# K's last group before the second pair, unread products in a gap, and half of A's gathers issued later, in a fused convolution and gated network

### What is the reference?

```python
def conv(u, length, log_dt, C, log_A_real, A_imag, D):     # u: 32 x 64 x 1024
    mask = arange(1024) < length[:, None]
    u_m = u * mask[:, None, :]
    A = -exp(log_A_real) + 1j * A_imag                     # 64 heads x 64 modes
    dtA = A * exp(log_dt)[:, None]
    Cs = C * (exp(dtA) - 1) / A
    K = 2 * einsum('hn,hnl->hl', Cs, exp(dtA[:, :, None] * arange(1024))).real
    y = irfft(rfft(u_m, n=2048) * rfft(K, n=2048), n=2048)[..., :1024]   # causal convolution
    return (y + u_m * D[:, None]) * mask[:, None, :]

def network(x, idx):                                       # F = 2752, 16 adapters of rank 16
    def lora(base, inp, A, B):
        return base + 0.5 * einsum('bor,bnr->bno', B[idx], einsum('bri,bni->bnr', A[idx], inp))
    gate = lora(x @ W_gate.T, x, A_gate, B_gate)
    up   = lora(x @ W_up.T,   x, A_up,   B_up)
    act = silu(gate) * up
    return lora(act @ W_down.T, act, A_down, B_down)

x = x + conv(x, ...)
x = x + network(x, idx)
```

### Which lines change?

K's last group (heads 8 to 15) is computed by TensorE ahead of pair 1 (heads 2 and 3), no longer inside it, with six products that nobody reads ahead of it and three behind; its tables, its output and its store move forward in the lists of VectorE and ScalarE, and the store is issued by ScalarE. Of A's 16 gathers, the first eight go one with each Toeplitz tile; the last eight wait until weight pieces have been used, two for each piece. A's products move one weight piece later, and A's second half is split behind piece 10. The sixth tile's split goes ahead of a weight piece's and of x's first part.

```diff
@@ -80,10 +80,13 @@
 SPLIT_PARTS = [(slice(0, 4), slice(0, C)), (slice(4, 6), slice(0, C)), (slice(6, 7), slice(0, C)),
                (slice(7, 8), slice(0, AHEAD)), (slice(7, 8), slice(AHEAD, C))]
-K_LAST_AT = (1, 3)
+FILL = [6, 3]
 MAGNITUDES_BEFORE = 12
-GATHERED_WITH = CB // PAIRS
+GATHERED_WITH = BG // PAIRS
+GATHERED_BEHIND = 2
 XP = 4
 X_PARTS = PAIRS // XP
 TW = L + HALF
@@ -127,9 +130,10 @@
     return TILES[PIECES[i][1]][2] if PIECES[i][0] == "down" and not doubled(PIECES[i][1]) else P
-A_AT = ("gu", 1, 2)
-TURNED_AT = ("gu", 1, 3)
-MASK_AFTER, SPLIT_AFTER = SLOTS + 3, SLOTS + 4
+A_AT = ("gu", 1, 3)
+TURNED_AT = ("gu", 1, 4)
+MASK_AFTER, SPLIT_AFTER = SLOTS + 4, SLOTS + 5
+A_REST_AFTER = SLOTS
 def gathered(i):
@@ -494,9 +498,6 @@
             sp.dma_start(xt[:, :, :, :, :], xt_d).then_inc(s_xt, 16)
             sp.wait_ge(s_zst, 16)
             for g in range(NG):
-                if g == EARLY:
-                    sp.wait_ge(s_ksb, g + 1)
-                    sp.dma_start(*k_rows(g)).then_inc(s_kst[g], 16)
                 sp.wait_ge(s_kst[g], 16)
                 for pair in range(GROUPS[g].start // 2, GROUPS[g].stop // 2):
                     toeplitz(pair)
@@ -578,12 +579,16 @@
             after()
             for c in range(C):
                 G.tensor_scalar(mask[:, c, :], lenf[:, :], cst[:, CPOS + c:CPOS + c + 1], None, ALU.is_gt).then_inc(s_mask, 1)
-            for b in range(CB):
+            for b in range(BG):
                 if b % GATHERED_WITH == 0:
                     pool.wait_ge(s_tthi, b // GATHERED_WITH + 2)
-                gather(agraw[:, b, :], agu_d, aoff[:, b:b + 1], s_ag[b // BG])
+                gather(agraw[:, b, :], agu_d, aoff[:, b:b + 1], s_ag[0])
             for tb in range(TB):
                 gather(raw0[tb][:, :], bg0_d, boff[:, tb, 0:1], s_first)
+            for b in range(BG, CB):
+                if b % GATHERED_BEHIND == 0:
+                    pool.wait_ge(s_used, (b - BG) // GATHERED_BEHIND + 1)
+                gather(agraw[:, b, :], agu_d, aoff[:, b:b + 1], s_ag[1])
             for i in range(SLOTS, NP):
                 if gathered(i):
                     load(i)
@@ -629,6 +634,10 @@
                           (d, q, i) == (C - 1, 1, 1))
             for n in range(PAIRS):
+                if n == 1:
+                    warm_up(FILL[0])
+                    k_group(EARLY)
+                    warm_up(FILL[1])
                 pe.wait_ge(s_xslo, 2 * (n // XP) + 2)
                 pe.wait_ge(s_ttlo, n + 2 if n else 1)
                 if n >= 6:
@@ -636,8 +645,6 @@
                 for d in range(C):
                     if (n, d) == (0, TCUT_LAG):
                         pe.wait_ge(s_ttlo, 2)
-                    if (n, d) == K_LAST_AT:
-                        k_group(EARLY)
                     for q in range(2):
                         for i in range(2):
                             last = conv(n, d, q, i)
@@ -883,13 +890,13 @@
             for h in range(GROUPS[1].stop, MAGNITUDES_BEFORE):
                 magnitudes(h)
             store_k(1)
-            for cols in TPARTS:
-                tt_hi(0, cols)
+            tt_hi(0, TPARTS[0])
             for h in range(MAGNITUDES_BEFORE, CH):
                 magnitudes(h)
+            tt_hi(0, TPARTS[1])
             sine(EARLY)
+            cosine_and_second_digit(EARLY)
             tt_hi(1)
-            cosine_and_second_digit(EARLY)
             def piece_hi(i):
                 slot = i % SLOTS
@@ -933,6 +940,7 @@
             piece_hi(0)
+            store_k(EARLY)
             tt_hi(2)
             piece_hi(1)
             xs_hi(1, slice(0, 1))
@@ -942,8 +950,8 @@
             tt_hi(4)
             piece_hi(3)
             tt_hi(5)
+            tt_hi(6)
             x_hi(0)
-            tt_hi(6)
             piece_hi(4)
             tt_hi(7)
             piece_hi(5)
@@ -959,10 +967,11 @@
             act.wait_ge(s_first, 16 * TB)
             for tb in range(TB):
                 copy(hi0[tb][:, :], raw0[tb][:, :]).then_inc(s_firsthi, 1)
-            a_hi(1)
             for i in range(SLOTS, NP):
                 piece_hi(i)
+                if i == A_REST_AFTER:
+                    a_hi(1)
                 for u in range(UNITS):
                     if ahead_of(unit_end(u), u) == i:
                         gate_silu(u)
@@ -1080,6 +1089,8 @@
                 yield step(V.tensor_tensor(t["ph"], over_steps(s["v"], g, 2 * NA), over_heads(CAB, g), ALU.mult))
                 yield step(V.tensor_scalar(t["k"], t["ph"], MAGIC, MAGIC, ALU.add, ALU.subtract))
                 V.tensor_tensor(t["k"], t["ph"], t["k"], ALU.subtract).then_inc(s_arg, 1)
+                if g == EARLY:
+                    yield count[0]
                 dve.wait_ge(s_arg, 2 * g + 1)
                 step(V.scalar_tensor_tensor(t["trig"][:, :, 0:NA], t["k"][:, :, 0:NA], -1.0, t["k"][:, :, 0:NA], ALU.mult, ALU.max))
                 V.scalar_tensor_tensor(t["e2"], t["k"][:, :, NA:], cst[:, CFOLD:CFOLD + 1], t["k"][:, :, NA:], ALU.mult, ALU.max).then_inc(s_arg, 1)
@@ -1143,9 +1154,11 @@
             arguments_2(1)
             k_out(1)
             xs_lo(0, slice(1, 2))
-            for cols in TPARTS:
-                tt_lo(0, cols)
-            arguments_2(3)
+            tt_lo(0, TPARTS[0])
+            arguments_2(2)
+            tt_lo(0, TPARTS[1])
+            arguments_2(1)
+            tables(EARLY)
             def piece_lo(i):
                 slot = i % SLOTS
@@ -1215,9 +1228,8 @@
                 sub(adsplit[:, 1, b, :], adraw[:, b, :], adsplit[:, 0, b, :].bitcast(F32)).then_inc(s_adlo, 1)
             tt_lo(1)
-            tables(EARLY)
+            k_out(EARLY)
             piece_lo(0)
-            k_out(EARLY)
             tt_lo(2)
             dve.wait_ge(s_mask, C)
             dve.wait_ge(s_xt, 16)
@@ -1232,10 +1244,10 @@
             tt_lo(5)
             piece_lo(2)
             evacuate(3)
+            tt_lo(6)
             piece_lo(3)
             x_lo(0)
             evacuate(4)
-            tt_lo(6)
             piece_lo(4)
             evacuate(5)
             tt_lo(7)
@@ -1254,11 +1266,12 @@
             for tb in range(TB):
                 dve.wait_ge(s_firsthi, tb + 1)
                 sub(lo0[tb][:, :], raw0[tb][:, :], hi0[tb][:, :].bitcast(F32)).then_inc(s_firstlo, 1)
-            for tb in range(TB):
-                a_lo(tb)
+            a_lo(0)
             for i in range(SLOTS, NP):
                 piece_lo(i)
+                if i == A_REST_AFTER:
+                    a_lo(1)
                 for u in range(UNITS):
                     if ahead_of(unit_end(u), u) == i:
                         gated(u)
```

### Where does the old version spend its time?

The page is one execution under the profiler, slowest core; times in us unless marked ns, Lnnn a source line. Parts: engine busy times, 40 slices in busy tenths (PEclk is TensorE's granted clock), DMA queues, the critical chain, the costliest instruction groups (busy, mean ns, idle before and its releaser), DMA issues.

```text
span 290.2 us, 3526 instructions; the slowest of 8 cores (287.5 to 290.2 us)
## 1 busy us (share of the span) xinstructions
PE 264.5 (91%) x1360; PEld 226.2 (78%) x1360; DVE 170.2 (59%) x285; ACT 141.6 (49%) x209; POOL 67.2 (23%) x76
## 2 busy tenths in 40 slices
PE   0166998798999999999999999999999999999995
PEld 0145898798988888888888888888888888888884
DVE  5885676857856559574785566677457433422012
ACT  6659921937344549454573744656455233221001
POOL 3704636460200248404600820200000000020000
PEclk9999799987999999999999999999999999999999
DMA  6659889532993485987997696786576444531004
GB/s 93 215 110 196 191 205 246 172 108 73 252 327 146 147 237 185 312 259 196 247 281 184 207 321 213 213 228 198 168 226 201 148 147 152 183 123 50 0 2 145
DMA packets 17777, 53.01 MB, mean 183 GB/s; under 512 B 3504, under 2 KB 5696, under 8 KB 17504
## 3 DMA queue, kind: packets, MB, share of 16 engines
q1 hardware_dynamic: 13536, 40.82, 48.3%
q0 software_dynamic: 3648, 11.67, 14.5%
q10 hardware_dynamic: 576, 0.30, 0.3%
HBM read 51.65 MB, written 1.12 MB: 182 GB/s over the span
## 4 chain that ended last, share of the span: by engine, by line
PE 81%; DMA 5%; issue 3%; SPq 2%; DVE 2%; ACT 2%; DVEq 0%
PE banks L601 79%; DMA ttraw<-k_pad 3%; DMA k_pad<-ksb 2%; PE banks L725 2%; SPq L490 1%; SPq L467 1%; PE banks L732 1%; DVE tt L1124 0%; ACT L832 0%; SPq L478 0%; ACT tt L828 0%; ACT mag L832 0%; DVE k L1082 0%; PE banks L660 0%; DVE prod L1289 0%
## 5 line engine op out<-in xcount | busy, mean ns | idle before, releaser
L1124 DVE TENSOR_TENSOR lo<-raw,hi 128x1024 fp32r<-128x1024 f32 (+1 forms) x82 | 94.1, 1158 | 67.8 <-ACT hi L828 67.6
L828 ACT ACTIVATE hi<-raw 128x1024 fp32r<-128x1024 f32 (+1 forms) x82 | 81.5, 1005 | 84.0 <-DMA raw<-wd 35.2
L601 PE MATMUL banks<-hi,xhi 128*128 128x512 f32 (+1 forms) x176 | 69.4, 394 | 0.9 <-ACT xhi L828 0.9
L601 PE MATMUL banks<-lo,xhi 128*128 128x512 f32 (+1 forms) x176 | 68.3, 388 | 0.0
L601 PE MATMUL banks<-hi,xlo 128*128 128x512 f32 (+1 forms) x176 | 47.6, 389 | 0.0
L601 PE MATMUL banks<-xs,tt 128*128 128x256 f32 (+11 forms) x256 | 37.4, 309 | 7.6 <-DVE tt L1124 5.8
L601 PEld LDWEIGHTS banks<-xs,tt 128*128 128x128 f32 x256 | 35.7, 202 | 9.4 <-issue 8.2
L601 PEld LDWEIGHTS banks<-hi,xhi 128*128 128x128 f32 x176 | 33.5, 190 | 7.0 <-ACT xhi L828 1.0
L601 PEld LDWEIGHTS banks<-hi,xlo 128*128 128x128 f32 x176 | 33.5, 191 | 6.4
L601 PEld LDWEIGHTS banks<-lo,xhi 128*128 128x128 f32 x176 | 33.6, 191 | 5.9
L601 PE MATMUL banks<-hi,acthi 128*128 128x512 f32 x88 | 36.5, 415 | 0.0
(11 more groups left out here) (149 smaller groups left out, 273.4 us busy)
## 6 DMA issues: line engine op xcount, KB each, us to landing
raw<-wg SPq DMA_DIRECT2D x40, 512.0 KB, 6.8
raw<-wd SPq DMA_DIRECT2D x22, 512.0 KB, 3.4
raw<-wg SPq DMA_DIRECT2D x8, 192.0 KB, 5.1
ttraw<-k_pad SPq DMA_DIRECT2D x10, 140.0 KB, 7.5
ttraw<-k_pad SPq DMA_DIRECT2D x4, 272.0 KB, 4.2
xr<-xr SPq DMA_DIRECT2D x1, 1024.0 KB, 7.1
xt<-xt SPq DMA_DIRECT2D x1, 1024.0 KB, 9.6
xr<-xr SPq DMA_DIRECT2D x2, 256.0 KB
```

What stands on the lines that cost most here:

```text
L601: return nc.tensor.matmul(out, w, x, start=start, stop=stop, skip_group_check=True)
L828: return nc.scalar.activation(out, in_, ACT.Copy)
L1124: return V.tensor_tensor(out, a, b, ALU.subtract)
```

### What were the times without the change?

| what | value |
|---|---|
| time, median of 3 runs | 292.69 us (291.73 to 293.86) |
| the profiled execution's own time, and its span | 292.36 us, 290.2 us |
| spans of the 8 cores | 287.5 to 290.2 us |
| TensorE busy | 264.5 us, 91% |
| VectorE, ScalarE, GpSimd busy | 170.2, 141.6, 67.2 us |
| chain that ended last | TensorE 81%, DMA 5%, issue 3% |
| the chain from 67.03 to 286.93 us | TensorE at every step |

### What was predicted before the run?

TensorE and its supply of Toeplitz tiles were taken as the bound. Convolutions gain 2.4 plus 4.3, together 6.7 us, less 1 us for A's late gathers and 0.7 us for late tiles: 5 us net, 287.8 us, range 285.3 to 291.3.

### Did it help?

Slower: a run takes 3.2% more time than it did.

The changed kernel takes 302.63 us (median of 10 runs, 300.91 to 304.16) where 293.69 us was measured before beside it: a ratio of 1.032, 95% interval 1.0289 to 1.0351. It is slower by about 9 us; 287.8 us was predicted. The profiled execution took 302.65 us with a span of 300.5 us on its slowest core, core 3 (before: 290.2 us on core 5), so the two traces differ by 10.3 us.

The account below looks back on a forecast made before the run.

Parts of the forecast that it names:

- strongest way to no gain: Late gathers land near 82 us among 512 KB pieces; TensorE stands 5 to 6 us, clock falls; about 292.5 us (within 1%: 0.20).
- 6.7 us gained by the convolutions: Eight convolutions on TensorE end 6.7 us earlier: 2.4 us around pair 1 plus 4.3 us from pairs 4 to 7.
- 1 us for the late gathers: Loss allowed at TensorE's wait for A, whose second half is gathered late; 1 us taken off the gain.
- 0.7 us for late tiles: Loss allowed for Toeplitz tiles that still reach the convolutions late; 0.7 us taken off the gain.
- The step that failed: A's last eight gathers start near 62 us, are split by 79 to 81 us; TensorE asks at about 80; cost 1 us.
- The lower clock after the pause: TensorE's clock falls after standing 5 to 6 us for A's late gathers; no separate size given.
- The first step: Pair 1, after K's last group, starts at about 29.4 us, warm, and ends near 33.8 us; about 2.4 us gained.
- The second step: Earlier K store and fewer gathers let pairs 4 to 7 arrive in time, removing waits and slow products; 4.3 us gained.

### Why was the prediction wrong?

The prediction expected 5 us less and named the course that came true, the late gathers, as its strongest way to no gain, at a price of 5 to 6 us and a time of 292.5 us. The change lost 3.2%: forecast were 6.7 us gained by the convolutions, less 1 us for the late gathers and 0.7 us for late tiles; on the slowest cores of the two traces the convolutions gained 2.4 us, and the late gathers cost 12.6 us.

**The main cause is the second half of A's gathers, moved behind the first weight pieces.** With all gathers early again, and K's new order kept, the time is that of before (ratio 0.9972, 0.9927 to 1.0017). With the gathers' move alone on the kernel before it is 302.42 us (ratio 1.0363). TensorE stood 8.0 to 9.9 us on every core until A's second half was split, and then ran A's products slowly.

**The step that failed: the end of the moved gathers, "I put their end at about 79 to 81 us", against TensorE asking for A at about 80 us, for a cost of 1 us.** On the slowest core TensorE asked at 83.0 us, and A's second half was ready only at 92.8 us, some 13 us later than put. By the prediction's own terms three things were too small. The gathers started at 67.1 us and not near 62 us; 4.3 us of this is the end of the convolutions, forecast 6.7 us earlier than before and 2.4 us earlier in fact. From the first issue to the last took 10.9 us, where 1.2 us each gives 8.4 us. And the last one, issued at 77.97 us, landed at 88.6 us, 10.6 us later, where the forecast end leaves about 4 to 6 us. The splits on ScalarE and VectorE were right (1.92 and 2.30 us). The prediction's own way to no gain had the gathers beside the burst of weight pieces, but landing near 82 us and with TensorE standing 5 to 6 us.

The signal that lets GpSimd start a gather, a weight piece used, is the one that frees a ring slot and lets the next 512 KB load start. So gathers and loads start together by the way the kernel is written: the first load was issued at 66.88 us, the first late gather at 67.12 us. The transfer engines were idle just before (share 0.00 from 64.6 to 67.1 us) and nearly full behind it:

```profile
57.70:64.60 6.90, 5.92 (x32) 5.58 (x32) 4.36 (x10) 2.90 (x4) 2.03 (x2) 0.75 0.17 57
64.60:67.10 2.50, 2.49 (x8) 2.50 (x9) 1.56 (x5) 1.93 (x3) 0.00 (x0) 0.52 0.00 0
67.10:90.00 22.90, 15.90 (x78) 14.11 (x76) 6.13 (x6) 3.63 (x5) 11.79 (x10) 0.87 0.91 262
```

(Stretches of the changed kernel's slowest core: start and end, length, the busy time and count of TensorE's products, its weight loads, VectorE, ScalarE and GpSimd; then the granted clock, the transfer share and GB/s.) With the loads held back until the gathers had landed, and the gathers issued as late as ever, the last one took 4.41 us instead of 10.60 us on the slowest cores (2.7 to 4.4 us instead of 7.9 to 10.6 us over all), and the stand fell to 0.8 to 4.1 us; the time fell only to 299.31 us (ratio 1.023), since the held loads then came late themselves. With the wait for used pieces taken out, so that the gathers started near 61 us instead of 67 us, the time was 295.67 us (ratio 1.0108): the stand was 0.8 to 4.5 us, but the last gather still landed among the loads, 7.9 to 9.4 us after its issue.

The Trainium skill, "DMA: Bandwidth & Descriptors", section "Issuing engines are not separate DMA queues", says that transfers started by the scalar, sync or gpsimd engine run on the same 16 DMA engines and interleave; the 4.41 and 10.60 us of the last gather, with the loads held back and with the loads beside it, agree. Its section "Anatomy of one DMA — SWDGE (gpsimd) path" fits the time of one transfer as 2.0 us plus its bytes at 436 GB/s; for 128 KB that is an estimate of 2.3 us, and the shortest landing of A's gathers in the changed kernel's trace was 2.6 us.

**The lower clock after the pause was named in the prediction's way to no gain and came true, but had no price of its own in the sum.** In the first 4.1 us after the stand (92.9 to 97.0 us) the granted clock was 0.50 (the 1.2 GHz level), and A's products took 8.6 us instead of 5.9 us. With the pause filled by unread products they took 5.9 to 6.0 us on the six cores where at most 1.4 us of standing was left. The Trainium skill, "TensorE: Matmul & The Clock Gate", section "Part 1: The HAM clock gate (the "warmup" mystery)", has this as a clock that is set by how busy the array has been; the trace agrees (1.00 from 74 to 83 us, 0.50 behind the stand).

**The first step, pair 1 earlier and at full rate, was right.** Predicted to start at 29.4 us, warm, with K's last group ahead of it, for a gain of 2.4 us; it started at 29.46 us, and pairs 1 to 4 ran at 135 ns a product and ended at 46.8 us instead of 48.8 us (slowest cores of the two traces). From 29.3 to 33.8 us the granted clock was 1.00 on all eight cores, and 0.50 to 0.77 on seven of them before.

**The second step, pairs 4 to 7 in time for another 4.3 us, was mis-sized.** In all, 6.7 us were expected of the convolutions' end; the profiled cores show 2.4 us and the medians of all cores 1.2 us. K's rows were stored 4.6 us earlier, but tile 4 reached ScalarE only 2.0 us and tile 5 only 0.8 us earlier (medians). The store itself took longer, and tile 5 took as long to land as before (profiled cores, before and then after):

```profile
34.36 1.96 DMA k_pad<-ksb
39.06 8.03 DMA ttraw<-k_pad
29.67 4.68 DMA k_pad<-ksb
37.09 8.18 DMA ttraw<-k_pad
```

So 2.7 us of the earlier store went into the store. The transfer share beside it was 0.67 after and 0.46 before, but it is also issued by ScalarE now and not by SyncE, and which of the two made it longer was not tried; with all gathers early ScalarE's store took 6.04 us at a share of 0.85. Taking the gathers out of the stretch did not help: with them back in, tile 5 came at 46.0 us instead of 46.3 us. For tile 6 weight pieces were in the way: with all gathers early, and pieces 4 to 8 loaded behind tile 7 as well, tile 6 came at 47.9 us instead of 50.6 us, and the convolutions ended at 61.6 us where they had ended at 63.1 us (medians of four cores of one chip against eight of another).

What stays open: no run took out the unread products alone, so it is not shown that they are what kept the clock up for pair 1. Why pair 7 still starts about 1 us late in the changed kernel was not tried by itself either; in its trace ScalarE has the high part of tile 7 done at 55.1 us, while VectorE is busy with a piece's split and with pair 5's sums until 56.4 us, and pair 7 starts right behind the low part.

### What carries over to other kernels?

When a transfer is moved out of a crowded stretch, look at what its new start signal starts as well: a slot signal that frees a ring also releases the loads of that ring, and a small gather then lands among them (here the last of eight 7.9 to 10.6 us after its issue instead of 2.7 to 4.4 us). Price a moved transfer by its landing among that company, from the issue of the last one to the last engine that has to touch it, and compare it with when the consumer will ask once the gain is in. An earlier store does not bring what it feeds as much earlier: here rows that were stored 4.6 us earlier brought their tiles 0.8 to 2.5 us earlier, in a stretch where the transfer share was 0.87. Moving the loads that stand ahead of a tile in its own queue brought one tile 2.7 us and another 1.1 us.

### What did the runs show of the hardware that was not expected?

A 128 KB gather landed in 2.6 us at best; the last of eight in a row landed 2.7 to 4.4 us after its issue with the 512 KB loads held back, and 7.9 to 10.6 us with them beside it. From the first to the last of the eight issues took 10.9 us. A store of 32 KB took 1.96 us when SyncE issued it at 34.36 us (transfer share 0.46) and 4.68 us when ScalarE issued it at 29.67 us (share 0.67).
